# A normalised attention layer over 128 batches: one program text from batch 1 on, another prologue, a fifth 16-bit block, and q's stationary layout by SBUF DMAs

**Profile.** How to read it: one execution, slowest core, us unless ns; L and a number is a source line. 1 busy time by engine, 2 the same in 40 slices (tenths; PEclk the granted TensorE clock), 3 DMA queues, 4 the chain that set the end, 5 groups by cost and what they waited for, 6 DMA issues and landing times.

```text
span 380.4 us, 8954 instructions; the slowest of 8 cores (377.1 to 380.4 us)
## 1 busy us (share of the span) xinstructions
PE 359.4 (94%) x3519; PEld 296.8 (78%) x3519; DVE 327.1 (86%) x696; ACT 310.4 (82%) x548; POOL 281.4 (74%) x251
## 2 busy tenths in 40 slices
PE   6578789999999999999999999999999999999995
PEld 2247657788888888887888888887888888888894
DVE  3798779999999999999999999999999998997711
ACT  1584877989898999999998999989998999969623
POOL 1653098999799797979788797979788797764911
PEclk9688899999999999999999999999999999999999
DMA  4321001020210303030200303030100101010111
GB/s 125 130 65 48 0 6 52 2 81 33 68 45 3 112 2 111 2 112 3 78 35 2 113 2 110 3 112 2 56 2 5 54 1 57 3 58 2 55 57 57
DMA packets 5370, 17.68 MB, mean 46 GB/s; under 512 B 592, under 2 KB 1104, under 8 KB 5328
## 3 DMA queue, kind: packets, MB, share of 16 engines
q1 hardware_dynamic: 5184, 16.91, 12.5%
q10 hardware_dynamic: 144, 0.20, 0.2%
HBM read 8.72 MB, written 8.39 MB: 45 GB/s over the span
## 4 chain that ended last, share of the span: by engine, by line
PE 84%; POOL 5%; ACT 3%; DVE 3%; DMA 3%; issue 1%; SPq 0%; POOLq 0%
PE zpsums L353 31%; PE energy L321 13%; PE zpsums L349 7%; PE zpsums L351 7%; PE zpsums L350 7%; PE bank_a L411 4%; PE bank_a L403 2%; PE bank_a L405 2%; PE bank_a L404 2%; PE bank_b L394 2%; PE bank_b L393 2%; PE bank_b L395 2%; DMA more_sb<-in_more 2%; POOL prob_pair L1023 2%; DVE energy L563 2%; DMA x_sb<-in_x 1%
## 5 line engine op out<-in xcount | busy, mean ns | idle before, releaser
L563 DVE TENSOR_SCALAR_CACHE_REDUCE energy<-energy,nbeta 128x1024 f32<-128x1024 f32 x126 | 161.9, 1287 | 12.8 <-PE energy L321 12.6
L353 PE MATMUL zpsums<-ut,prob 128*128 128x129 f32 x1016 | 141.8, 282 | 0.3 <-POOL ut L1013 0.3
L353 PEld LDWEIGHTS zpsums<-ut,prob 128*128 128x128 f32 x1016 | 124.7, 193 | 0.6 <-POOL ut L1013 0.4
L1023 POOL TENSOR_TENSOR prob_pair<-wide,prob_pair 128x1024 bf16<-128x1024 f32 x45 | 95.4, 2134 | 0.0
L351 PE MATMUL zpsums<-ut_hi,prob_pair 128*128 128x129 f16 x476 | 87.8, 220 | 0.0
L349 PE MATMUL zpsums<-ut_hi,prob_pair 128*128 128x129 f16 x476 | 87.7, 222 | 0.1
L350 PE MATMUL zpsums<-ut_lo,prob_pair 128*128 128x129 bf16 x476 | 87.7, 219 | 0.0
L820 ACT ACTIVATE wide<-energy,nbias_up 128x1024 f32<-128x1024 f32 x60 | 66.6, 1110 | 19.6 <-DVE nbias_up L568 19.6
L820 ACT ACTIVATE prob<-energy,nbias 128x1024 f32<-128x1024 f32 x63 | 70.4, 1117 | 11.2 <-DVE energy L563 11.2
L321 PE MATMUL energy<-q_mov,q_sta 128*128 128x512 f16 x252 | 76.4, 387 | 2.8 <-ACT wide L820 1.5
L1013 POOL TENSOR_TENSOR ut<-u_raw,ut 128x512 f32<-128x512 f32 (+1 forms) x33 | 38.7, 1173 | 32.6 <-DVE ut L594 30.4
(11 more groups left out here) (159 smaller groups left out, 596.4 us busy)
## 6 DMA issues: line engine op xcount, KB each, us to landing
x_sb<-in_x SPq DMA_DIRECT2D x15, 512.0 KB, 3.9
out_y<-xhy SPq DMA_DIRECT2D x15, 512.0 KB, 2.9
x_sb<-in_x SPq DMA_DIRECT2D x2, 256.0 KB, 5.1
out_y<-xhy SPq DMA_DIRECT2D x1, 256.0 KB, 2.6
out_y<-xhy SPq DMA_DIRECT2D x2, 128.0 KB, 1.9
first_sb<-in_first ACTq DMA_DIRECT2D x1, 192.0 KB, 5.1
more_sb<-in_more SPq DMA_DIRECT2D x1, 131.5 KB, 6.2
```

The lines of the kernel that those rows point to most:

```text
L353: mm = pe.matmul(z, prob_f32(b, n)[:, cols], ut[:, b % 2, n, :], start=(n == 0), stop=(n == T - 1))
L563: lowest = dve.tensor_scalar(e_block(b, k)[:, :], e_block(b, k)[:, :], nbeta[:, :], None, ALU.mult, ALU.min, accum_out=nbias[:, k:k + 1])
L1023: pool.tensor_tensor(prob_lo(b, n), wide[:, n, :], prob_hi(b, n), ALU.subtract).then_inc(pool_lo_done, 1)
```

**Starting point.**

- median of 3 runs: 381.06 us (380.61 to 381.35)
- profiled execution: its own time: 382.25 us
- profiled execution: span of the slowest core: 380.4 us (all cores 377.1 to 380.4)
- busy: TensorE matmuls: 359.4 us, 94%
- busy: VectorE: 327.1 us, 86%
- busy: ScalarE: 310.4 us, 82%
- busy: GpSimd: 281.4 us, 74%
- granted TensorE clock, mean of each core: 0.977 to 0.988
- HBM traffic: 45 GB/s over the span

**Computes.**

```python
h = jnp.maximum(_layernorm(x, axis=-1), 0.0)
x_q = jnp.einsum('dc,bcn->bnd', wq, h); x_k = jnp.einsum('dc,bcn->bdn', wq, h)
energy = jnp.einsum('bnd,bdm->bnm', x_q, x_k)
attn = jax.nn.softmax(energy, axis=-1)
attn = attn / (EPS + attn.sum(axis=1, keepdims=True))
x_v = jnp.einsum('dc,bcn->bdn', wv, h) + bv[None, :, None]
x_r = jnp.einsum('bdn,bnm->bdm', x_v, attn)
t = jnp.einsum('dc,bcn->bdn', wt, h - x_r) + bt[None, :, None]
t = (t - bn_mean[None, :, None]) * jax.lax.rsqrt(bn_var + BN_EPS)[None, :, None]
t = t * gamma[None, :, None] + beta[None, :, None]
return x + h + jax.nn.relu(t)
```

**Change tried.**

- Iteration c = 1 uses the loop's text, so that all but one of batch 0's `attend` blocks run in it; before, some of them ran ahead of batch 1's energies.
- `SPLIT = 5`: a fifth block of each batch from 1 on goes into `attend` in 16 bits. ScalarE makes its high part, GpSimd its rest; `ut_hi` and `ut_lo` get a second, smaller piece; `attend` takes the blocks in the order 0 to 3, 5 to 7, 4.
- ScalarE writes q's high part straight into `q_sta`. From batch 1 on VectorE makes only `q_mov`, and four transfers from SBUF to SBUF for each batch copy two groups of partitions of `q_mov` into `q_sta`.
- The prologue: the first weight transfer is 168 columns of 128 partitions in place of 384; the 4-fold `wq` and the identity are made on the chip; the second is 64 KB and is issued ahead of the later batches. Statistics of batch 1 move behind q of batch 0. Three groups of warm-up matmuls (8, 3, 5) replace one of 16.
- GpSimd makes the high and low parts of `wt` and of `g`, and one step of the norm falls away. The order of the work within an iteration changes on every engine.

The core of the diff:

```diff
-    WARM_UPS = 16
+    SPLIT = 5
+    WARM_UPS = (8, 3, 5)
...
+        def attend_order(b):
+            return [*range(HB), *range(SPLIT, T), *range(HB, SPLIT)] if b else list(range(T))
...
+            sp.dma_start(more_sb[:, :], more_weights).then_inc(more_in, 16)
             for b in range(1, SLOTS):
                 sp.dma_start(x_sb[:, b, :], x[b]).then_inc(x_in[b], 16)
-                if b == 1:
-                    sp.dma_start(more_sb[:, :], more_weights).then_inc(more_in, 16)
+            def move_q(b):
+                for g in range(2):
+                    sp.wait_ge(split_done, 2 * b + g + 1)
+                    for group, rest in ((1, 2), (3, 3)):
+                        sp.dma_start(q_sta[group * D:(group + 1) * D, b % 2, halves(g)],
+                                     q_mov[rest * D:(rest + 1) * D, b % 2, halves(g)]).then_inc(q_moved[g], 16)
...
+                if has(c + 1):
+                    move_q(c + 1)
...
-            attend(0, 1)
-            for k in range(T):
-                if k == 1:
-                    attend(0, 2, range(HB, T))
...
-            for c in range(2, B):
+            for c in range(1, B):
                 energies(c, 0)
-                attend(c - 2, T - 1)
                 energies(c, 1)
+                if has(c - 2):
+                    attend(c - 2, T - 1)
                 attend(c - 1, 0)
-                attend(c - 1, 1)
-                energies(c, 2)
                 if has(c + 1):
                     project_q(c + 1, 0)
+                energies(c, 2)
+                attend(c - 1, 1)
                 energies(c, 3)
-                transform(c - 2, 1)
+                if has(c - 2):
+                    transform(c - 2, 1)
+                project_u(c, 0)
+                energies(c, 4)
                 attend(c - 1, 2)
-                energies(c, 4)
+                energies(c, 5)
                 attend(c - 1, 3)
-                project_u(c, 0)
-                energies(c, 5)
                 if has(c + 1):
                     project_q(c + 1, 1)
                 attend(c - 1, 4)
                 energies(c, 6)
+                project_u(c, 1)
+                energies(c, 7)
                 attend(c - 1, 5)
-                energies(c, 7)
                 transform(c - 1, 0)
-                project_u(c, 1)
                 attend(c - 1, 6)
...
             def split_q(b, g, mov=True, sta=True):
+                high = q_sta[:, b % 2, half]
                 dve.wait_ge(qhi_done, 2 * b + g + 1)
                 if mov:
-                    ins = dve.scalar_tensor_tensor(q_mov[:, b % 2, half], q_hi[:, half], mask_mov, bank[:, :],
-                                                   ALU.mult, ALU.add)
+                    ins = dve.scalar_tensor_tensor(q_mov[:, b % 2, half], high, mask_mov, bank[:, :], ALU.mult, ALU.add)
...
-                if sta:
-                    dve.scalar_tensor_tensor(q_sta[:, b % 2, half], q_hi[:, half], mask_sta, bank[:, :],
-                                             ALU.mult, ALU.add).then_inc(split_done, 1)
+                if sta and b == 0:
+                    dve.scalar_tensor_tensor(high, high, mask_sta, bank[:, :], ALU.mult, ALU.add).then_inc(split_done, 1)
...
+                softmax(c, 5)
+                high_prob(c, 4)
                 scale_z(c - 1, 2)
+                high_ut(c, 0)
                 softmax(c, 6)
-                high_ut(c)
...
                 high_prob(c, 2)
-                low_prob(c, 1)
                 if has(c + 2):
                     layer_norm(c + 2)
+                low_prob(c, 1)
                 scale_u(c, 0)
                 low_prob(c, 2)
                 low_prob(c, 3)
-                finish(c - 2, 1)
+                low_prob(c, 4)
+                if has(c - 2):
+                    finish(c - 2, 1)
```

More of the change, by code:

```diff
@@ L48, in gnn_block @@
     HB = T // 2
+    SPLIT = 5
     QUARTER = N // 4
+    D4, D = P, P // 4
     SLOTS = 4
@@ L77, in gnn_block @@
         hid_lo = sb("hid_lo", [P, SLOTS, N], F16)
-        q_hi = sb("q_hi", [P, N], F16)
+        q_sta = sb("q_sta", [P, 2, N], F16)
         q_mov = sb("q_mov", [P, 2, N], F16)
[L80 to L85, removed]
+        prob = sb("prob", [P, 2, T - SPLIT, N])
+        wide = sb("wide", [P, SPLIT, N])
+        prob_pair = sb("prob_pair", [P, 2, SPLIT, 2, N], F16)
         u_raw = sb("u_raw", [P, T, P])
         ut = sb("ut", [P, 2, T, W])
-        ut_hi = sb("ut_hi", [P, 2, HB, W], F16)
-        ut_lo = sb("ut_lo", [P, 2, HB, W], BF16)
+        ut_hi = sb("ut_hi", [P, 2, SPLIT, W], F16)
+        ut_lo = sb("ut_lo", [P, 2, SPLIT, W], BF16)
         zt = sb("zt", [P, 2, T, P])
@@ L148, in gnn_block @@
         t_scale = sb("t_scale", [P, 1])
[L150 to L153, removed]
+        wv_sb, wq_sb, wt_sb = first_sb[:, 0:C], first_sb[:, C:C + D], more_sb
+        mask_mov, mask_sta, var_p, gamma_p, bt_p, mean_p, beta_p, bv_p = (
+            first_sb[:, C + D + i:C + D + i + 1] for i in range(8))
         max_rows, max_all = bank_b[0:2, 0:P], bank_b[:, P:P + 2]
@@ L162, in gnn_block @@
         y_out = [sem(f"y_out{i}") for i in range(SLOTS)]
+        q_moved = [sem(f"q_moved{g}") for g in range(2)]
         idle_ready = sem("idle_ready")
@@ L224, in split, with split_half @@
         def split(b, n):
-            return b > 0 and n < HB
+            return b > 0 and n < SPLIT
+        def split_half(g):
+            return slice(g * HB, SPLIT if g else HB)
+        def attend_order(b):
+            return [*range(HB), *range(SPLIT, T), *range(HB, SPLIT)] if b else list(range(T))
         def soft_eps(b):
@@ L309, in energies @@
             def energies(b, k):
+                if b and k % HB == 0:
+                    pe.wait_ge(q_moved[k // HB], 32 * b)
                 if b and k == 0:
@@ L323, in energies, with attend @@
                 mm.then_inc(energy_done, 1)
-            def attend(b, m, blocks=range(T)):
+            def attend(b, m):
                 if m % 2 == 0 and (m >= 4 or b > 0):
@@ L332, in attend @@
                     pe.wait_ge(prob_done, T - 2)
[L333 to L340, removed]
+                z, order = z_block(b, m), attend_order(b)
+                first, last = order[0], order[-1]
+                for n in order:
+                    if m == 0 and n == 0:
+                        pe.wait_ge(ut_done, 2 * b + 1)
+                    elif m == 0 and n == (SPLIT if b else HB):
+                        pe.wait_ge(ut_done, 2 * b + 2)
                     cols = slice(m * P, (m + 1) * P)
                     if split(b, n):
-                        if (m, n) == (0, 0):
-                            pe.wait_ge(ut_hi_done, b)
-                            pe.wait_ge(ut_lo_done, b)
+                        if m == 0 and n % HB == 0:
+                            pe.wait_ge(ut_hi_done, 2 * (b - 1) + n // HB + 1)
+                            pe.wait_ge(ut_lo_done, 2 * (b - 1) + n // HB + 1)
                         if m == 0:
@@ L348, in attend @@
                         hi, lo = prob_hi(b, n)[:, cols], prob_lo(b, n)[:, cols]
-                        pe.matmul(z, hi, ut_hi[:, b % 2, n, :], start=(n == 0), stop=False)
+                        pe.matmul(z, hi, ut_hi[:, b % 2, n, :], start=(n == first), stop=False)
                         pe.matmul(z, hi, ut_lo[:, b % 2, n, :], start=False, stop=False)
-                        pe.matmul(z, lo, ut_hi[:, b % 2, n, :], start=False, stop=False)
+                        mm = pe.matmul(z, lo, ut_hi[:, b % 2, n, :], start=False, stop=(n == last))
                     else:
                         mm = pe.matmul(z, prob_f32(b, n)[:, cols], ut[:, b % 2, n, :],
-                                       start=(n == 0), stop=(n == T - 1))
-                if T - 1 in blocks:
-                    mm.then_inc(z_done, 1)
+                                       start=(n == first), stop=(n == last))
+                mm.then_inc(z_done, 1)
             def project_q(b, g):
                 if b == 1:
-                    pe.wait_ge(u_raw_done, g + 1)
-                elif b == 2:
-                    pe.wait_ge(split_done, 2 + g + 1)
+                    if g:
+                        pe.wait_ge(limit_step, 1)
+                    else:
+                        pe.wait_ge(u_raw_done, 2)
                 elif b and g == 0:
                     pe.wait_ge(u_raw_done, 2 * (b - 1))
-                elif b:
+                elif b >= 3:
                     pe.wait_ge(relu_done, 2 * (b - 3) + 2)
@@ L378, in project_u @@
             def project_u(b, g):
-                if b == 0:
-                    pe.wait_ge(split_done, g + 1)
-                    pe.wait_ge(setup_dve, G_DONE)
+                if b == 0 and g == 0:
+                    pe.wait_ge(split_done, 1)
+                    pe.wait_ge(g_low_done, 1)
                 elif g:
@@ L424, in transform, with warm_up @@
                 add_zt(b, range(g * HB, (g + 1) * HB), bank_a[:, :])
+            def warm_up(count):
```

(102 more changed lines are left out.)

270 lines of the change are left out of this document (87 added, 183 removed).

**Estimate beforehand.** The prediction took TensorE to bound the kernel, busy in all 21.34 us of an iteration, with ScalarE becoming a second limit. Its sum was 381.1 - 4.3 (14 iterations) - 0.5 (last batch) - 4 (start) = 372.3 us, range 366.5 to 379.5 us.

**After the run.** Change in run time: +1.3%.

| | before | after |
|---|---|---|
| median | 381.2 us (380.6 to 381.9) | 386.1 us (385.9 to 386.1) |
| ratio to before | | 1.0127 (1.0109 to 1.0144) |
| span of the profiled core | 380.4 us | 384.4 us |
| first row maximum of batch 1 | 38.1 us | 32.3 us |
| first row maximum of batch 2 | 61.9 us | 54.8 us |

What follows compares the result with a forecast made beforehand.

Steps and rivals of the forecast that it cites:

- The saving on TensorE: In attend, the fifth block in 16 bits saves about 0.066 us a column block, 0.53 us a batch, giving 20.8 us an iteration.
- VectorE loses two passes of 0.74 us: In each iteration VectorE drops two q_sta passes of 0.74 us; ScalarE becomes the second limit, so 21.0 us is expected.
- The forecast for ScalarE: In each iteration ScalarE gets a high part of 1.05 us and a ut_hi piece of 0.25 us, together 20.7 us.
- The start: Before the steady part: q of batch 0 some 1.5 us sooner, batch 1 3 us or more sooner; put at 4 us.
- The end: The last batch, whose attend runs in the tail, was to gain 0.5 us.
- The way to the other side: ScalarE and GpSimd still wait for inputs: iteration 21.34 + 0.3 us or so, start gains nothing, about 385 us.
- A chance of 0.08: The chance given to the whole kernel becoming slower, beside 0.88 for faster by over 0.2% and 0.04 for within 0.2%.

**Why the prediction was wrong.**

The forecast was 372.3 us, faster; the kernel took 386.1 us against 381.2 us, ratio 1.0127 (1.0109 to 1.0144).

**Main cause.** It is the fifth 16-bit block, through the waits that it gives VectorE beside GpSimd. With that block alone undone and all else changed, the kernel took 376.8 us, which is 9.3 us less than with it and 1.2% less than before; the iteration went from 22.06 back to 21.34 us, with TensorE busy throughout again. With the block kept and only one small VectorE pass, the scaling of the row sums, given a shape that does not wait, the kernel took 380.8 us, and its best core ran seven iterations in a row at 21.0 us.

**The saving on TensorE.** The forecast took 0.53 us of TensorE's work from an iteration. The pace of the matmuls bears it out, nearly: an `attend` went from 1.64 to 1.58 us. It was worth nothing here, since TensorE got a wait of 1.0 us an iteration in its place. On the core that ran at 21.0 us with TensorE busy throughout, it was worth 0.34 us.

**VectorE loses two passes of 0.74 us, so only ScalarE is a second limit, and the iteration is 21.0 us.** This is the step that failed. The sum took each VectorE pass at its old length and put the new second piece of `ut_lo` at nothing. By its terms VectorE would be busy 18.6 us an iteration (20.12 less twice 0.74); it was busy 21.24 us, and 18.85 us with the fifth block undone. The length of a VectorE pass depends on what GpSimd does at that moment. The pass that makes `ut_lo` went from 0.67 to 1.63 us, the scaling of the row sums from 0.16 to 1.08 us, and a piece of 0.47 us came on top. Before, the scaling ran and the `ut_lo` pass began in the 2.1 us in which GpSimd sat idle; the fifth block's rest (2.4 us) filled that gap. The trace shows the scaling end as GpSimd's instruction ends, at 141.70 us. With the fifth block undone these passes took 0.67 and 0.17 us. The page "SBUF — State Buffer" of the Trainium skill, section "SBUF: two separate sides", states such a rule: VectorE and GpSimd share a pair of ports as an exclusive lock, held for a whole instruction, against VectorE passes in a 2-port mode or, where the GpSimd instruction reads SBUF, with two SBUF inputs. The trace agrees for the two passes with two SBUF inputs: `ut_lo` took 0.67 us alone and 1.63 us beside GpSimd, and the rest of block 0 took 1.22 us at its shortest and 3.21 us where it started just behind a GpSimd rest. It would have let one see beforehand that filling GpSimd's gap costs VectorE time. The scaling has one input; that it waits as 128x3 and not as 128x1 is measured, and which mode it ran in no trace here shows.

The forecast for ScalarE was right (20.7 us, 20.64 measured). In the sum a small slip changes nothing: 21.34 less 21.0 is 0.34 us, 4.8 and not 4.3 us over 14 iterations.

**What sets the 22.06 us** is not one full engine. Giving VectorE two more passes, 1.3 us of work, lengthened the iteration by 0.2 us only (22.26 us). Taking away TensorE's wait for the piece, by its order alone, left 22.01 us, with a chain that goes round over VectorE (8.0 us) and ScalarE (14.0 us) without touching TensorE. Cutting GpSimd's added pass to an eighth gave 21.81 us, that and making the piece early 21.74 us, that and `project_q` first 21.48 us. Each time another wait took over.

The reading that fits all runs is a circle VectorE, ScalarE, VectorE, which the fifth block lengthened by a high part (0.95 us), a piece (0.47 us) and some 1.9 us of waits beside GpSimd, and which had slack before. Of these the high part and the piece do not by themselves cost the time. With the scaling in three 128x1 passes (0.28 us together) one core did all of that work in 21.0 us an iteration, with TensorE busy throughout and 1.3 us for `ut_lo`. Another core of the same execution took some 22.3 us at the same granted clock, for another reason: there the chain went round over GpSimd (17.9 us) and the store of y (4.4 us), for which GpSimd waited 1.3 us, and `ut_lo` took 2.4 us. So five blocks can run at the forecast's 21.0 us; the waits beside GpSimd stand in the way first, and a GpSimd that is busy 20.8 us of an iteration leaves little room for a late store. Why the store lands later on some cores stays open.

Moving the statistics of the batch after next behind a later row maximum, with `project_q` first (387.8 us and 22.01 us without that move), brought 410.9 us, an iteration of 23.74 us: it shortened one part of the circle by 0.9 us and lengthened the other by 2.6 us, 1.5 of them the statistics and 1.1 a longer wait beside GpSimd (3.21 in place of 2.10 us for the rest of block 0).

**The start.** The forecast gave it 4 us: right in direction, too small. Batch 2 began 7.1 us sooner (54.8 against 61.9 us). Batch 0's first row maximum came 2.9 us sooner (15.2 against 18.1 us), more than the 1.5 us forecast, and batch 1's 5.8 us sooner. Which part of the new prologue gave how much was not tried.

**The end.** The forecast gained 0.5 us there. It took 1.8 us more; in the kernel with four blocks it took 1.2 us more (42.5 us) too, so that much belongs to the new order.

**The way to the other side** named waits of ScalarE and GpSimd at 385 us, with a start that gains nothing. The time came close by luck, by another sum: a start that gained 7.1 us and iterations that each lost 0.7 us, through waits of VectorE, which it did not name. A chance of 0.08 was too low where, by the forecast's own terms, TensorE, ScalarE and GpSimd would each be busy about 95% or more of the iteration.

**What to carry to other kernels.**

Before giving GpSimd more work, look at what VectorE does in GpSimd's idle time: those passes may be short only because GpSimd is idle. Judge a shift of work between engines by the handoffs that close a circle from one iteration to the next, and not by the busiest engine's sum: with all four engines near full, one pass over three columns that waited 0.9 us for GpSimd stood between 22.06 us an iteration and, on the best core, 21.0 us, and giving it another shape took 5.3 us off the kernel. Compare the cores as well: where they differ with the same program and clock, the faster one shows what the order can reach, and the slower one which wait comes next. When a change bundles a start and a loop, time them apart; here the loop hid a start worth 7 us.

**What the runs showed of the hardware.**

- A VectorE pass over 128x3 float32 values took 1.08 us beside GpSimd's work and 0.17 us (as 128x4) without, while three of 128x1 took 0.28 us together beside the same GpSimd work. The wait thus depends on the shape, and for so small a pass it is most of the length.
- The wait shows as busy time of VectorE, not as idle time. A kernel with 1.3 us more VectorE work an iteration showed 0.3 us more busy time (21.4 against 21.1 us), while the waiting passes got shorter.
- VectorE waits for one GpSimd instruction, not for a run of them: a pass of 1.2 us that started just behind the first of three rests took 3.21 us, and the three rests took 7.30 us.
- GpSimd waits too: its three rests took 7.30 us in a row where VectorE's rest of block 0 came ahead of or between them, against 3 x 2.13 = 6.4 us.
- Cores that run the same program at the same granted clock (1.00 in these stretches) can settle into different iterations: 21.0 us on one, 21.9 to 22.6 us on another. On the slower one the 512 KB store of y landed after 4.0 us in the median and GpSimd waited for it, on the faster one after 2.9 us.
- An order of the same instructions decides a lot: 23.74 against 22.01 us an iteration, with no engine busier than 91%.
